# Six dense experts instead of four, two of them made ahead of the expert loop and four inside it

### What does this kernel compute?

```python
probs = softmax(x @ gate_weight.T)                       # 2048 x 32
topv, topi = top_k(probs, 8); topv = topv / topv.sum()
active = topv * layer_alpha >= 0.05                      # or the likeliest alone
combine[token, topi] += normalised(topv * active)
for e in range(32):                                      # dense in the reference
    g, u = split(x @ w_gu[e].T)                          # 256 -> 2 x 96
    out += (silu(g) * u) @ w_d[e].T * combine[:, e]      # 96 -> 256
x = x + out
```

### What does the change do?

Experts 4 and 5 become dense too. Their rows and columns stay in the routing's lists (28 wide), set to zero. Ahead of the loop only the gate-ups of experts 0 and 1 are made, 16 units instead of 32. The gate-ups of experts 2 to 5 are made beside the loop's steps: VectorE combines silu, weight and the up half straight from PSUM, and TensorE turns the results and sums six down projections in one PSUM bank. Tile 15 is done ahead of the loop, tile 0 beside the first four blocks, tiles 1 to 14 beside 14 steps. Of the gate-up units ahead of the ranks 10 remain (16 before), and none come after the columns.

```diff
-ND = 4
-ES = E - ND
+ND = 6
+FIRST = 4
+ES = E - FIRST
-        MIN_STEPS = NT + 1
-        DUNITS = NT * ND // 2
-        BEFORE_RANKS, BEFORE_ROWS = 8 * ND // 2, 13 * ND // 2
+        BESIDE = NT - 2
+        MIN_STEPS = BESIDE + 1
+        EARLY_UNITS, BEFORE_RANKS = NT, 10
...
+        def in_front(beside_tiles):
+            for c in range(RING):
+                for f in beside_tiles.get(c, ()):
+                    f(DenseTile(-1))
...
             # pipeline(): the first RING slots
+                for f in beside_tiles.get(c, ()):
+                    f(DenseTile(0))
             # pipeline(): each slot c of step i < BESIDE
-                    if c in beside:
-                        beside[c](i)
+                    for f in beside.get(c, ()):
+                        f(DenseTile(i + 1))
...
             # TensorE
-            for k in range(BEFORE_ROWS, DUNITS):
-                dense_gate_up(DenseUnit(k))
+            def dense_gate_up(p):
+                def run(d):
+                    wait_past(eng, F.dense_added, d.dve(-1) if p == 1 else d.dve(1))
+                    for k in range(KC):
+                        ins = eng.matmul(ps[:, PDG, 0:2 * GU], xnT[:, k, d.t * P:(d.t + 1) * P],
+                                         wgu_sb[:, k, p * 2 * GU:(p + 1) * 2 * GU], start=k == 0, stop=k == KC - 1)
+                    ins.then_inc(F.dense_pe, 1)
+            def dense_turn_h(p):
+                def run(d):
+                    turned = RING * d.g + p - 1
+                    wait_past(eng, F.hT, turned)
+                    if p > 0:
+                        eng.wait_ge(F.dense_added, d.dve(p))
+                    for e in range(2):
+                        h = early_h[:, d.t, e * INTER:(e + 1) * INTER] if p == 0 else dense_h[:, p - 1, e, :]
+                        ins = eng.transpose(ps[0:INTER, PH, (1 + e) * P:(2 + e) * P], h, ident[:, :])
+                    ins.then_inc(F.dense_pe, 1)
+            def dense_down(p):
+                def run(d):
+                    eng.wait_ge(F.dense_act, d.act((2, 4, 5)[p]))
+                    if p == 0:
+                        wait_past(eng, F.dense_added, d.dve(0))
+                    for e in range(2):
+                        ins = eng.matmul(ps[:, PDY, 0:D], dense_hT[:, p, e * P:(e + 1) * P],
+                                         wd_sb[:, (2 * p + e) * D:(2 * p + e + 1) * D],
+                                         start=p == 0 and e == 0, stop=p == 2 and e == 1)
+            beside_tiles = {0: (dense_gate_up(1), dense_turn_h(0)), 1: (dense_down(0), dense_gate_up(2), dense_turn_h(1)),
+                            2: (dense_down(1), dense_turn_h(2)), 3: (dense_down(2),)}
+            in_front(beside_tiles)
...
             # ScalarE
+            beside_tiles = {0: (dense_silu(1), dense_copy_h(0)), 1: (dense_silu(2), dense_copy_h(1)), 2: (dense_copy_h(2),)}
...
             # VectorE
-            eng.tensor_tensor(all_(act_bf), left[:, :, ND:], prob[:, :, ND:], ALU.not_equal).then_inc(F.told, 1)
+            did(eng.tensor_tensor(all_(act_bf), left[:, :, FIRST:], prob[:, :, FIRST:], ALU.not_equal))
+            eng.memset(act_bf[:, :, 0:ND - FIRST], 0.0).then_inc(F.told, 1)
+            def dense_hidden(p):
+                def run(d):
+                    eng.wait_ge(F.dense_act, d.act((0, 1, 3)[p]))
+                    for e in range(2):
+                        ins = eng.scalar_tensor_tensor(
+                            out=dense_h[:, p - 1, e, :], in0=dense_s[:, e, :],
+                            scalar=cw[:, :, :].rearrange("p t e -> p (t e)")[:, ds(d.t * E + 2 * p + e, 1)],
+                            in1=ps[:, PDG, e * GU + INTER:(e + 1) * GU], op0=ALU.mult, op1=ALU.mult)
+                    ins.then_inc(F.dense_added, 1)
+            beside_tiles = {0: (dense_hidden(1),), 1: (dense_hidden(2),), 3: (dense_add,)}
...
             # GpSimd: 16 products instead of 32, and the weighting of two experts instead of four
-            for k in range(DUNITS):
+            for k in range(EARLY_UNITS):
...
-                eng.tensor_tensor(out=h, in0=h, in1=cw[:, i * U:(i + 1) * U, 0:ND].unsqueeze(3).broadcast_to([P, U, ND, INTER]),
+                eng.tensor_tensor(out=h, in0=h, in1=cw[:, i * U:(i + 1) * U, 0:2].unsqueeze(3).broadcast_to([P, U, 2, INTER]),
```

More of the change, by code:

```diff
@@ L178, in build @@
         sidx = sb("sidx", [P, RING], U32)
-        dense_h = sb("dense_h", [P, NT * ND * INTER])
+        cw = sb("cw", [P, NT, E])
+        early_h = sb("early_h", [P, NT, 2 * INTER])
         experts_part = ctx
@@ L190, in build @@
         pad_to_scaled = sb("pad_to_scaled", [P, 4 * NT * E - PARTS * LOW * 4])
-        act, cw = (per_expert(n) for n in ("act", "cw"))
+        act = per_expert("act")
         dense_g = sb("dense_g", [P, 2, 2, INTER])
@@ L229, in build @@
         hT = sb("hT", [INTER, 2, P])
-        dense_hT = sb("dense_hT", [INTER, ND, P])
+        dense_s = sb("dense_s", [P, 2, INTER])
+        dense_h = sb("dense_h", [P, 2, 2, INTER])
+        dense_hT = sb("dense_hT", [INTER, 3, 2 * P])
         yo = sb("yo", [P, RING, D])
@@ L517, in expert_of, with __init__, pe, act @@
             return (b.word >> (EBITS * b.in_word)) & (E - 1)
-        PX, PDH, PGU, PDY, PH = 0, 1, (2, 5), 3, 4
-        MIN_STEPS = NT + 1
-        DUNITS = NT * ND // 2
-        BEFORE_RANKS, BEFORE_ROWS = 8 * ND // 2, 13 * ND // 2
-        class DenseUnit:
-            def __init__(self, k):
-                self.k, self.t, self.pair, self.ring = k, k // (ND // 2), k % (ND // 2), k % 2
-                self.bank = k % 4
-                self.h = dense_h[:, k * 2 * INTER:(k + 1) * 2 * INTER].rearrange("p (e n) -> p e n", e=2)
+        PX, PDG, PGU, PDY, PH = 0, 1, (2, 5), 3, 4
+        BESIDE = NT - 2
+        MIN_STEPS = BESIDE + 1
+        EARLY_UNITS, BEFORE_RANKS = NT, 10
+        class EarlyUnit:
+            def __init__(self, k):
+                self.k, self.t, self.ring, self.bank = k, k, k % 2, k % 4
+        class DenseTile:
+            def __init__(self, g):
+                self.g, self.turn, self.t = g, g + 1, NT - 1 if isinstance(g, int) and g < 0 else g
+            def pe(self, n):
+                return EARLY_UNITS + 6 * self.turn + n
+            def act(self, n):
+                return EARLY_UNITS + 5 * self.turn + n
+            def dve(self, n):
+                return 3 * self.turn + n
+        def in_front(beside_tiles):
+            for c in range(RING):
+                for f in beside_tiles.get(c, ()):
+                    f(DenseTile(-1))
         def pipeline(eng, steps, stages, words=False, beside_tiles={}, written_out=False):
@@ L544, in step @@
                         f(Block(i, RING + c - lag, word, RING - 1 + c - lag))
-                    if c in beside:
-                        beside[c](i)
+                    for f in beside.get(c, ()):
+                        f(DenseTile(i + 1))
             if written_out:
-                for i in range(NT):
+                for i in range(BESIDE):
                     step(i, beside_tiles)
             else:
-                with eng.Fori(0, NT) as i:
+                with eng.Fori(0, BESIDE) as i:
                     step(i, beside_tiles)
-            with eng.Fori(NT, steps) as i:
+            with eng.Fori(BESIDE, steps) as i:
                 step(i, {})
@@ L589, in experts_tensor, with early_gate_up @@
             gate_logits(NT // U - 1)
-            def dense_gate_up(d):
+            def early_gate_up(d):
                 if d.k >= 4:
@@ L594, in dense_gate_up @@
                 for k in range(KC):
-                    ins = eng.matmul(ps[:, d.bank, 0:2 * GU], xnT[:, k, d.t * P:(d.t + 1) * P],
-                                     wgu_sb[:, k, d.pair * 2 * GU:(d.pair + 1) * 2 * GU], start=k == 0, stop=k == KC - 1)
+                    ins = eng.matmul(ps[:, d.bank, 0:2 * GU], xnT[:, k, d.t * P:(d.t + 1) * P], wgu_sb[:, k, 0:2 * GU],
+                                     start=k == 0, stop=k == KC - 1)
                 ins.then_inc(F.dense_pe, 1)
@@ L601, in experts_tensor @@
             for k in range(BEFORE_RANKS):
-                dense_gate_up(DenseUnit(k))
+                early_gate_up(EarlyUnit(k))
             eng.wait_ge(F.told, F.ACT)
@@ L614, in experts_tensor @@
             ins.then_inc(F.made, 1)
-            for k in range(BEFORE_RANKS, BEFORE_ROWS):
-                dense_gate_up(DenseUnit(k))
+            for k in range(BEFORE_RANKS, EARLY_UNITS):
+                early_gate_up(EarlyUnit(k))
             eng.wait_ge(F.told, F.ROWS)
@@ L622, in experts_tensor @@
             ins.then_inc(F.made, 1)
-            for k in range(BEFORE_ROWS, DUNITS):
-                dense_gate_up(DenseUnit(k))
-            eng.wait_ge(F.dense_act, DUNITS)
+            eng.wait_ge(F.dense_act, EARLY_UNITS)
             for n, t in placed_tiles():
@@ L642, in experts_tensor @@
                 for q in range(PARTS):
```

(78 more changed lines are left out.)

### What did one profiled run look like?

One profiled execution on the slowest core, in us unless ns is written; L12 is line 12 of the kernel. 1 busy time (PEld: TensorE's weight loads), 2 busy tenths in 40 slices (PEclk: granted clock), 3 DMA queues, 4 the chain that ended last, 5 costly groups with the idle time before them and its releaser, 6 DMA issues.

```text
span 1232.3 us, 23971 instructions
## 1 busy us (share of the span) xinstructions
PE 939.7 (76%) x6492; PEld 721.1 (59%) x6493; DVE 658.5 (53%) x2482; ACT 498.8 (40%) x1221; POOL 731.4 (59%) x796
## 2 busy tenths in 40 slices
PE   5779757777778607899999999987795577878760
PEld 4666435655556306777777777765553455656540
DVE  4355692323323247888888888884449332232221
ACT  2223333223222234667677676673233222223220
POOL 1013616888888773666666666663244387888874
PEclk9978978999999857999999999997698798899895
DMA  9950003555555550000000000002400155555557
GB/s 342 290 193 10 1 1 72 90 88 86 90 89 86 79 149 2 1 2 2 2 2 2 2 2 2 2 2 95 188 1 1 44 87 87 86 88 90 87 75 217
DMA packets 59838, 87.27 MB, mean 71 GB/s; under 512 B 9984, under 2 KB 54272, under 8 KB 59136
## 3 DMA queue, kind: packets, MB, share of 16 engines
q0 software_dynamic: 28416, 41.24, 20.4%
q1 hardware_dynamic: 30608, 43.14, 10.4%
q10 hardware_dynamic: 720, 1.65, 0.4%
HBM read 50.73 MB, written 35.27 MB: 70 GB/s over the span
## 4 chain that ended last, share of the span: by engine, by line
PE 23%; DVE 14%; DMA 13%; issue 8%; POOL 3%; ACT 1%; POOLq 1%; DVEq 0%; SPq 0%; ACTq 0%
DMA acc<-yo,sidx 10%; DVE ps L1474 4%; PE ps L1299 4%; PE ps L1269 3%; PE ps L595 3%; PE ps L1284 3%; PE ps L1228 2%; DMA wgu_sb<-wgu 1%; DVE top L1474 1%; POOL xg L995 1%; DVE low1h L880 1%; PE ps L1232 1%; PE ps L1243 1%; PE ps L1237 1%; PE ps L1239 1%
## 5 line engine op out<-in xcount | busy, mean ns | idle before, releaser
L1005 POOL DMA_INDIRECT acc<-yo,sidx x148 | 234.7, 1586 | 51.5 <-issue 37.2
L1474 DVE CUSTOM_DVE_ANT_0 ps<-ps,cst 128x256 f32<-128x256 f32 x512 | 206.2, 451 | 48.4 <-PE ps L1269 46.6
L1569 POOL TENSOR_SCALAR_AFFINE_SELECT expd<-expd 128x512 f32<-128x512 f32 x256 | 157.8, 634 | 105.7 <-ACT expd L1417 101.4
L995 POOL DMA_INDIRECT xg<-table,gidx x148 | 145.7, 984 | 112.1 <-DVE gidx L920 65.7
L1417 ACT ACTIVATE expd<-ps 128x512 f32<-128x512 f32 x256 | 147.9, 603 | 76.0 <-PE ps L1284 74.8
L737 ACT ACTIVATE xgT<-ps 128x256 f32<-128x256 f32 x148 | 56.9, 384 | 252.8 <-PE ps L670 252.8
L933 DVE COPY sidx<-idx 128x1 uint32 (+1 forms) x148 | 22.7, 154 | 249.6 <-DMA acc<-yo,sidx 249.6
L679 PE MATMUL ps<-wgu_sb,xgT 128*128 x592 | 143.6, 369 | 0.8 <-issue 0.5
L670 PE MATMUL ps<-ident,xg 128*128 128x128 f32 x296 | 67.0, 311 | 99.9 <-DMA xg<-table,gidx 93.4
L670 PEld LDWEIGHTS ps<-ident,xg 128*128 128x128 f32 x296 | 36.5, 152 | 139.2 <-DMA xg<-table,gidx 119.9
L679 PEld LDWEIGHTS ps<-wgu_sb,xgT 128*128 128x128 f32 x592 | 102.8, 207 | 21.0 <-issue 19.5
(11 more groups left out here) (219 smaller groups left out, 1994.6 us busy)
## 6 DMA issues: line engine op xcount, KB each, us to landing
wgu_sb<-wgu SPq DMA_DIRECT2D x2, 6144.0 KB, 18.5
acc<-zeros SPq DMA_DIRECT2D x4, 2176.0 KB, 28.6
expd<-acc SPq DMA_DIRECT2D x8, 512.0 KB, 6.7
xnT<-acc SPq DMA_DIRECT2D x16, 256.0 KB, 7.1
wd_sb<-wd SPq DMA_DIRECT2D x1, 3072.0 KB, 33.1
xg<-table,gidx POOLq DMA_INDIRECT x148, 2.9
acc<-yo,sidx POOLq DMA_INDIRECT x148, 3.8
x_res<-x SPq DMA_DIRECT2D x4, 512.0 KB, 10.6
```

What stands on the lines that cost most here:

```text
L995: eng.indirect_dma_start(out=xg[:, b.u, :], out_offset=None, in_=table, in_offset=bass.IndirectOffsetOnAxis(ap=gidx[:, b.u:b.u + 1], axis=0))\
L1005: eng.indirect_dma_start(out=F.accs[b.u % NACC], out_offset=bass.IndirectOffsetOnAxis(ap=sidx[:, b.u:b.u + 1], axis=0), in_=yo[:, b.u, :], ...
L1474: eng.tensor_tensor_reduce(out=scores, in0=scores, in1=cc(f"mask{at.slot}"), scale=1.0, scalar=-BIG, op0=ALU.add, op1=ALU.max, accum_out=t ...
L1569: eng.affine_select(out=e, in_=e, compare_op=ALU.is_ge, fill=0.0, base=0, pattern=[[0, 4], [-sign, P]], channel_multiplier=sign).then_inc( ...
```

### How fast was the old version?

| what | before |
|---|---|
| median of three runs | 1233.42 us (1232.45 to 1233.74) |
| the profiled execution's own time | 1234.29 us |
| its span | 1232.3 us |
| PE, DVE, ACT, POOL busy | 939.7, 658.5, 498.8, 731.4 us |
| mean granted TensorE clock | 0.899 |
| routing and loop, first layer | about 87 to 437 us |
| gathers and scatters (indirect DMA on POOL) | 148 and 148 |

### What was expected?

The prediction took GpSimd to pace the expert loop before and TensorE to bound its dense steps after. Its terms, -42 - 38 + 22 + 10 = -48 us, gave about 1185 us, between 1158 and 1212 us.

### What happened to the run time?

The edit saved 6.6% of the run time.

The changed kernel takes 1151.54 us (median of four runs, 1148.6 to 1153.04) against 1232.93 us before: a ratio of 0.934, 95% interval 0.9317 to 0.9364. That is 81 us faster, 33 us more than forecast, and outside the stated range. The profiled execution, the fastest of the four, took 1148.6 us, its span 1146.8 us, so the two profiles differ by 85.5 us and the medians by 81.

A forecast was written before the change was run, and what follows sets the result against it.

The forecast's parts named there:

- routing, fewer early units and less weighting: In the routing: VectorE's waits shrink, -11 us a layer, and placing runs free of GpSimd's weighting, -10 a layer; -42 us.
- blocks that leave the loop: In the expert loop: experts 4 and 5 leave the lists, about five blocks a layer, three steps in all; -38 us.
- dense steps bound by TensorE: In the expert loop: close to 4 us added exceeds TensorE's 2.9 us slack; 28 steps of 13.5 us, +22 us.
- ramp ahead of the loop: Before the loop's first blocks: two tiles per layer move there and their chain holds blocks up; +5 us a layer, +10.
- The way to slower that was named: In dense steps: TensorE waits for VectorE's products, held by scatter landings; 16.3 us a step, +101 us, near 1264; slower 0.06.

### Why was the prediction wrong?

The forecast was 1185 us, from four terms; the time is 1151.5 us. Two of the four came out at their size.

| term | forecast | shown |
|---|---|---|
| routing, fewer early units and less weighting | -42 | -43 in the traces; 42 came back when they were put back |
| blocks that leave the loop | -38 | -50; 50 to 52 came back with them |
| dense steps bound by TensorE | +22 | 0 |
| ramp ahead of the loop | +10 | +10.6 |

**The main cause of the gain** is two things of nearly equal size: sixteen blocks fewer in the expert loop (putting them back alone cost 50 us) and a shorter routing (putting the old early units and the longer weighting back alone cost 40 us). **The step that failed** is that a dense step would take 13.5 us and be bound by TensorE. It takes 12.75 us as before, bound by GpSimd's gather and scatter, 3.19 us a block, so the 22 us put down for it were 0.

What was wrong in that step was TensorE's load before the change, not what was added. The 50.0 us busy of 65 us were read as 9.8 us of work a step and 2.9 us to spare. But there TensorE waited between blocks, and the same work shows more busy time there than in a full stream. TensorE's timeline of the kernel before, one block (turn, gate-up, turn, down) and the start of the next:

```profile
300.67 0.44 PE L670 MATMUL ps<-ident,xg 128*128 128x128 f32 x2
301.07 0.91 PE L679 MATMUL ps<-wgu_sb,xgT 128*128 x4
301.82 0.27 PE L687 MATMUL ps<-ident,hh 128*96 128x128 f32 x1
301.93 0.60 PE L694 MATMUL ps<-wd_sb,hT 96*128 x2
303.76 0.44 PE L670 MATMUL ps<-ident,xg 128*128 128x128 f32 x2 [1.24 <-DMA xg<-table,gidx]
...
```

From 300.67 the block runs to the end of its last matmul at 302.53: 1.86 us. In the kernel after, where work always follows, the same four groups:

```profile
205.65 0.38 PE L715 MATMUL ps<-ident,xg 128*128 128x128 f32 x2
205.87 0.81 PE L724 MATMUL ps<-wgu_sb,xgT 128*128 x4
206.53 0.27 PE L735 MATMUL ps<-ident,hh 128*96 128x128 f32 x1
206.63 0.60 PE L742 MATMUL ps<-wd_sb,hT 96*128 x2
207.07 1.45 PE L676 MATMUL ps<-wgu_sb,xnT 128*128 128x384 f32 x4
...
219.11 1.45 PE L676 MATMUL ps<-wgu_sb,xnT 128*128 128x384 f32 x4
...
```

From 205.65 to 207.07, when the next work begins, are 1.42 us. Of the 0.44 us between the two, 0.16 is the end of the last matmuls, which the next work overlaps (0.60 us long, 0.44 us to the next start); the rest lies in later starts, above all of the gate-up, 0.40 us behind the turn before and 0.22 after. Why those starts were later no run shows. Over four blocks the difference is 1.8 us a step, so by this estimate the load before was nearer 8 us than 9.8, with some 4.8 us to spare. The 4 us added then fit: from 207.07 to 219.11, one whole step while TensorE caught up with the ramp, are 12.0 us, under GpSimd's 12.75. The room left was measured: 0.65 us more of TensorE work a step changed the time by 2 us, where 18 were due if TensorE set the pace, and 2.6 us more a step cost 52 us, of which 48 are 28 steps of 14.5 us instead of 12.75. A busy share of 97% was thus no sign that the engine was the bound; nor was 77% a measure of its slack. Two smaller slips do not touch this: 9.8 us and close to 4 us added make 13.8 us and not 13.5, which would have put the term at some 31 us, and 21 blocks in 65 us are 3.10 us each and not 3.15, where the scatters themselves are 3.19 apart.

The Trainium skill, "TensorE: Matmul & The Clock Gate", section "Part 2: What happens when you issue a matmul", says that the drain of one matmul overlaps the start of the next, so that a lone matmul costs more than one in a stream. The trace agrees for the 0.16 us above: the block's last matmuls show 0.60 us, and in the stream the next work begins 0.44 us after their start.

**The block term was mis-sized.** About five blocks for the two experts in each layer were rounded to three steps in all; two steps went in each layer, four in all, 16 blocks. The price per block was right, 3.17 us forecast and 3.19 measured. By the reference's routing, counted from its inputs and not from a run, experts 4 and 5 have three blocks each in both layers: 74 and 70 listed blocks became 68 and 64, which the loop's steps of four had rounded up to 76 and 72 before and hold without a rest after. Six blocks are one and a half steps, and the rounding made two of them in each layer. That the second layer had stood at its lowest number of steps before, 72 blocks, was a rival; with experts 4 and 5 listed again, their dense share weighted with zero and the lowest number at 64 blocks, the layer took 72, so the routing asked for them. After the change the second layer stands at the new lowest number, 64, and by the same count its routing asks for just as many.

**The routing term held, and its reason too.** It put down 11 us a layer for VectorE's waits on the ranks and columns behind dense gate-ups, and 10 us for placing instructions slowed beside GpSimd's weighting. The rank wait lost 7.15 us in the first layer and 7.7 us in the second; of the 5.02 us for the columns 1.6 remained in the first layer; the placing lost its slow instructions. The slowness came with GpSimd's work: before, its weighting ran beside the placing, four instructions in 12.36 us,

```profile
147.80 12.36 POOL L980 TENSOR_TENSOR dense_h<-dense_h,cw 128x1536 f32<-128x1536 f32 x4
```

and VectorE's timeline of the same time shows high1h at 3.09 us, against 0.55 us for the same size after:

```profile
147.88 3.09 DVE L877 TENSOR_TENSOR high1h<-high_f,numbers 128x784 f16<-128x784 f16 x1 [3.43 <-ACT tok1h L724]
...
```

The two engines took turns. GpSimd's first instruction ran from 147.80 to 150.55 us, and high1h, begun at 147.88, ended at 150.97. GpSimd's second, begun at 150.51, ended at 153.59, and VectorE's low1h, begun at 150.90, ended at 154.54. The four slow instructions of VectorE each took about 2.55 us longer than the same after (high1h 3.09 against 0.55 us, low1h 3.64 against 1.09). With the old early work put back in instructions half as large, of which the first took 1.47 us, eight instructions of VectorE each took about 1.27 us longer (high1h up to 1.83 us, low1h 2.35). The Trainium skill, "SBUF — State Buffer", section "Who interferes with whom", says that a VectorE instruction with two SBUF inputs contends with a GpSimd instruction that reads SBUF, through a shared port pair that is an exclusive lock. The trace agrees: the ends of the two engines' instructions alternate, 150.55, 150.97, 153.59, 154.54 us.

**The ramp term was right in sum, in part by luck.** The forecast was 5 us a layer for the two tiles moved into the ramp, held up by the chain gate-up, silu, product, transpose, down. Measured are 8.1 and 2.6 us. Leaving out the tile ahead of the loop gave back 3.4 us in the first layer and 0.2 in the second. Without it TensorE was still busy 18.49 of the 18.59 us from the first block's turn to the first scatter, some 11 of them with the dense work of the tiles beside the first blocks; before, it was busy 12.28 of 14.00 us. That points to this work for the rest, but no run left it out, so it is not shown.

**The way to slower that was named**, TensorE waiting for VectorE's new products until a step takes 16.3 us, did not come about: nearly all of GpSimd's gaps between transfers in the loop stayed at 0.30 us, and the step at 12.75.

### What carries over to other kernels?

Where an engine has gaps, its busy time can overstate its work, as here by 1.8 us in 9.8: before calling it full, take a packed stretch of the same instructions and add up start to start. Work moved out of a stage where it holds up the critical engine into a loop paced by another engine was free here up to that engine's period, 12.75 us, and a dose of extra work measures how much room is left. Count what a data-dependent loop will lose in whole steps, and give the range for the rounding.

### What did the runs show of the hardware that was not expected?

VectorE's two-input instructions of the placing and GpSimd's weighting took turns where they met: each of VectorE's took about 2.55 us longer beside GpSimd instructions of which the first took 2.75 us, and about 1.27 us longer beside instructions half as large (1.47 us). So the size of the instructions did not change the loss. With GpSimd's work in eight instructions (15.1 us) instead of four (12.4 us), eight placing instructions ran slow instead of four, each by less: 15.95 us for four tiles against about 5.9 us undisturbed, and 13.15 us for two tiles against about 3.0 us, a loss of 10 us either way.

TensorE work that filled an idle time ahead of the ramp was not all cost: without it TensorE stood idle for 6.89 us, and the first gate-up behind ran at a granted clock of 0.50 (1.2 GHz) and took 2.77 us; with it the same gate-up ran at 1.00 (2.4 GHz) and took 1.45 us.
